# DLRM tower: the last tile gathered by quarters, lookups a period ahead, the last two layers turned

## What was changed

The last tile has 4 hot fields and 28 gathered ones. Its gathers are laid out by quarters: one gather brings 32 samples of 4 fields, so units 0 and 1 complete the first quarter's samples, units 6 and 7 the last quarter's, and the dots of a quarter wait for its units alone. From period 1 on, the lookups 0 to 2 of a tile stand in the period before its own. The tower of the second last tile and the first six dot groups of the last tile stand in the last period, between its units; after it come `d6 d7` and the last tower. The second layer takes the hidden values as the stationary operand, so that samples come out on partitions; bias, ReLU, the product with `W_top3` and the sum over its 256 values are two VectorE instructions, and a tile's output is stored from 128 partitions. Tables and weights are loaded in pieces of at most 2 KB.

```diff
 def schedule(t, n_tiles):
     if t == 0:
         order = "c0 c1 c2 c3 c4 l0 c5 l1 c6 l2 c7 l3 l4"
     elif t == 1:
-        order = "d0 c0 d1 l0 d2 c1 d3 l1 d4 c2 d5 c3 l2 d6 c4 l3 d7 c5 c6 l4 c7"
+        order = "d0 c0 d1 l0 d2 c1 d3 l1 d4 c2 d5 l2 d6 c3 d7 l3 c4 l4 c5 l0+ c6 l1+ l2+ c7"
+    elif t < n_tiles - 1:
+        order = ("c0 d0 f l3 d1 1.0 c1 1.1 d2 l4 d3 1.2 c2 1.3 d4 c3 d5 2.0 d6 2.1 c4 d7 "
+                 "l0+ c5 l1+ c6 l2+ c7")
     elif t == n_tiles - 1:
-        order = ("c0 d0 f l0 c1 d1 1.0 1.1 d2 c2 l1 d3 c3 1.2 1.3 d4 l2 c4 d5 l3 c5 2.0 2.1 d6 "
-                 "l4 c6 d7 3 c7")
-    elif t < n_tiles:
-        order = ("c0 d0 f l0 c1 d1 1.0 1.1 d2 c2 l1 d3 c3 1.2 1.3 d4 c4 l2 d5 c5 2.0 2.1 d6 "
-                 "c6 l3 d7 3 c7 l4")
+        order = ("c0 d0 f l3 d1 1.0 d2 1.1 c1 d3 1.2 d4 1.3 d5 d6 2.0 2.1 d7 c2 c3 f+ d0+ 1.0+ 1.1+ "
+                 "d1+ c4 1.2+ 1.3+ d2+ c5 d3+ 2.0+ 2.1+ d4+ c6 d5+ c7")
     else:
-        order = "d0 f d1 1.0 d2 1.1 d3 1.2 d4 1.3 d5 2.0 d6 2.1 d7 3"
-    return [(x[0], int(x[1:].lstrip(".") or 0)) for x in order.split()]
+        order = "d6 d7"
+    late = {"c": 0, "l": 0, "d": 1, "f": 2, "1": 2, "2": 2}
+    return [(x[0], int(x[1:].strip(".+") or 0), t - late[x[0]] + x.count("+")) for x in order.split()]
...
-    return HOT
+    return HOT - 1 if t == n_tiles - 1 else HOT
...
+def in_quarters(x):
+    by_quarter = x.reshape(QUARTERS, P // QUARTERS, -1, QUARTERS)
+    return by_quarter.transpose(3, 1, 0, 2).reshape(P, -1)
...
-                    sp.dma_start(loaded[j % LOADED][p], rows_of[p]).then_inc(table_landed[j % LOADED], 16)
+                    sp.dma_start(loaded[j % LOADED][p], rows_of[p], max_dma_last_dim=MAX_PIECE).then_inc(table_landed[j % LOADED], 16)
...
-            sp.dma_start(w1_sb[:], w1).then_inc(weights_landed, 16)
+            sp.dma_start(w1_sb[:], w1, max_dma_last_dim=MAX_PIECE).then_inc(weights_landed, 16)
...
+                    sp.dma_start(out[n * P:(n + 1) * P, :].rearrange("(g q) a -> q g a", q=Q), y_all[:, n:n + 1]).then_inc(y_stored, 16)
...
             def dots(n, k):
-                if k == 0:
+                quarter = k * QUARTERS * DG // SQ
+                if k == 0 or n == TILES - 1 and k * DG % (SQ // QUARTERS) == 0:
                     for moved in ring_moved:
-                        pe.wait_ge(moved, uses_before(n + 1))
+                        pe.wait_ge(moved, uses_until(n, quarter))
...
-                    last = pe.matmul(hid2_ps[:, m, :], w2_sb[:, c, m * P:(m + 1) * P], hid1[:, c, :],
-                                     start=(c == 0), stop=(c == C1 - 1))
...
+                for c in range(u * C1 // 2, (u + 1) * C1 // 2):
+                    last = pe.matmul(hid2_ps[:], hid1[:, c, :], w2_sb[:, c, :], start=(c == 0), stop=(c == C1 - 1))
...
-            def layer3(n):
-                pe.wait_ge(hid2_moved, (n + 1) * C2)
-                for c in range(C2):
-                    last = pe.matmul(y_ps, w3_sb[:, c:c + 1], hid2[:, c, :], start=(c == 0), stop=(c == C2 - 1))
-                last.then_inc(y_ready, 1)
...
-            copy(turned[t % 2][:, c, :, slots[0]:slots[-1] + 1],
-                 ring_ps[use % RING][:, c, 0:len(slots), :].rearrange("p f s -> p s f")).then_inc(ring_moved[c], 1)
...
+                quarter = k * QUARTERS // UNITS
+                samples, fields_in = slice(quarter * P // QUARTERS, (quarter + 1) * P // QUARTERS), QUARTERS
...
+            copy(turned[t % 2][:, c, samples, slots[0]:slots[-1] + 1],
+                 ring_ps[use % RING][:, c, 0:len(slots) // fields_in, :].rearrange("p a (f s) -> p s (a f)", f=fields_in)
+                 ).then_inc(ring_moved[c], 1)
...
+            def finish(n):
+                dve.wait_ge(hid2_ready, n + 1)
+                if n == 0:
+                    dve.wait_ge(ends_landed, 32)
+                dve.tensor_tensor(hid2[:], hid2_ps[:], b2_sb[:], ALU.add).then_inc(hid2_moved, 1)
+                dve.wait_ge(hid2_moved, n + 1)
+                dve.scalar_tensor_tensor(hid2[:], hid2[:], 0.0, w3_sb[:], ALU.max, ALU.mult, accum_out=y_all[:, n:n + 1]).then_inc(y_made, 1)
```

More of the change, by code:

```diff
@@ L24, with hots @@
 ROWS = 7
+QUARTERS = 4
+MAX_PIECE = 2048
 HIDDEN = 512
-def hots(t):
-    return HOT
+def hots(t, n_tiles):
+    return HOT - 1 if t == n_tiles - 1 else HOT
 def schedule(t, n_tiles):
@@ L41, in schedule, with units @@
     elif t == 1:
-        order = "d0 c0 d1 l0 d2 c1 d3 l1 d4 c2 d5 c3 l2 d6 c4 l3 d7 c5 c6 l4 c7"
+        order = "d0 c0 d1 l0 d2 c1 d3 l1 d4 c2 d5 l2 d6 c3 d7 l3 c4 l4 c5 l0+ c6 l1+ l2+ c7"
+    elif t < n_tiles - 1:
+        order = ("c0 d0 f l3 d1 1.0 c1 1.1 d2 l4 d3 1.2 c2 1.3 d4 c3 d5 2.0 d6 2.1 c4 d7 "
+                 "l0+ c5 l1+ c6 l2+ c7")
     elif t == n_tiles - 1:
-        order = ("c0 d0 f l0 c1 d1 1.0 1.1 d2 c2 l1 d3 c3 1.2 1.3 d4 l2 c4 d5 l3 c5 2.0 2.1 d6 "
-                 "l4 c6 d7 3 c7")
-    elif t < n_tiles:
-        order = ("c0 d0 f l0 c1 d1 1.0 1.1 d2 c2 l1 d3 c3 1.2 1.3 d4 c4 l2 d5 c5 2.0 2.1 d6 "
-                 "c6 l3 d7 3 c7 l4")
-    else:
-        order = "d0 f d1 1.0 d2 1.1 d3 1.2 d4 1.3 d5 2.0 d6 2.1 d7 3"
-    return [(x[0], int(x[1:].lstrip(".") or 0)) for x in order.split()]
-def units(t, n_fields):
-    h = hots(t)
+        order = ("c0 d0 f l3 d1 1.0 d2 1.1 c1 d3 1.2 d4 1.3 d5 d6 2.0 2.1 d7 c2 c3 f+ d0+ 1.0+ 1.1+ "
+                 "d1+ c4 1.2+ 1.3+ d2+ c5 d3+ 2.0+ 2.1+ d4+ c6 d5+ c7")
+    else:
+        order = "d6 d7"
+    late = {"c": 0, "l": 0, "d": 1, "f": 2, "1": 2, "2": 2}
+    return [(x[0], int(x[1:].strip(".+") or 0), t - late[x[0]] + x.count("+")) for x in order.split()]
+def units(t, n_tiles, n_fields):
+    h = hots(t, n_tiles)
     n = n_fields - h
-    sizes = [n // UNITS + (k < n % UNITS) for k in range(UNITS)]
+    many = UNITS // QUARTERS if t == n_tiles - 1 else UNITS
+    n //= UNITS // many
+    sizes = [n // many + (k < n % many) for k in range(many)] * (UNITS // many)
     return [range(h + sum(sizes[:k]), h + sum(sizes[:k + 1])) for k in range(UNITS)]
@@ L91, in pick_order @@
     return rows[:, :, None], columns[None, None, :]
+def in_quarters(x):
+    by_quarter = x.reshape(QUARTERS, P // QUARTERS, -1, QUARTERS)
+    return by_quarter.transpose(3, 1, 0, 2).reshape(P, -1)
 def lay_out_ids(ids, fields):
     of_tile = ids[:, fields].reshape(-1, P, len(fields))
-    gathered = of_tile.transpose(1, 0, 2).reshape(-1, P)
+    gathered = of_tile.copy()
+    h = hots(len(of_tile) - 1, len(of_tile))
+    gathered[-1, :, h:] = in_quarters(of_tile[-1, :, h:])
+    gathered = gathered.transpose(1, 0, 2).reshape(-1, P)
     looked_up = of_tile[:, :, :HOT].transpose(0, 2, 1).reshape(-1, P)
@@ L103, in first_rows @@
 def first_rows(_, table_rows, fields):
-    begin = np.concatenate([[0], np.cumsum(table_rows)])
-    return np.tile(begin[fields], (P, 1)).astype(np.int32)
+    begin = np.tile(np.concatenate([[0], np.cumsum(table_rows)])[fields], (P, 1))
+    last = begin.copy()
+    last[:, HOT - 1:] = in_quarters(begin[:, HOT - 1:])
+    return np.concatenate([begin, last]).astype(np.int32)
 def dlrm_tower(nc, dense, ids, starts, table, table_rows, fields, w1, b1, w2, b2, w3, out):
@@ L130, in dlrm_tower, with first_use, uses_until @@
     assert all(table_rows[f] == V for f in fields[:HOT])
-    uses = [(t, kind, k) for t in range(TILES) for kind, k in schedule(t, TILES) if kind in "cl"]
+    uses = [(t, kind, k) for period in range(TILES) for kind, k, t in schedule(period, TILES) if kind in "cl"]
     use_no = {use: n for n, use in enumerate(uses)}
+    units_of = [units(t, TILES, N) for t in range(TILES)]
     cold = [(t, k) for t in range(TILES) for k in range(UNITS)]
     cold_no = {unit: n for n, unit in enumerate(cold)}
[L137 to L146, removed]
+    assert all(max(map(len, of_tile)) <= FG and of_tile[-1][-1] == N - 1 for of_tile in units_of)
+    assert sorted(uses) == sorted([(t, "c", k) for t, k in cold]
+                                  + [(t, "l", k) for t in range(TILES) for k in range(hots(t, TILES))])
+    one_hots = [(0, h) for h in range(hots(0, TILES))]
+    one_hots += [(t + 1, k) for t, kind, k in uses if kind == "l" and t + 1 < TILES and k < hots(t + 1, TILES)]
+    def first_use(t):
+        return min(use_no[use] for use in uses if use[0] == t)
+    def uses_until(t, quarter):
+        many = UNITS if t < TILES - 1 else UNITS // QUARTERS * (quarter + 1)
+        return 1 + max(use_no[use] for use in uses if use[0] == t and (use[1] == "l" or use[2] < many))
     def landed_count(n):
-        return 16 * sum(len(units(t, N)[k]) for t, k in cold[n % ROWS:n + 1:ROWS])
-    def fields_of(t, kind, k):
-        return units(t, N)[k] if kind == "c" else range(k, k + 1)
+        return 16 * sum(len(units_of[t][k]) for t, k in cold[n % ROWS:n + 1:ROWS])
     with ExitStack() as ctx:
@@ L168, in dlrm_tower @@
         ids_all = sb("ids_all", [P, TILES, N], I32)
-        starts_sb = sb("starts_sb", [P, N], I32)
```

(144 more changed lines are left out.)

24 lines of the change are left out of this document (4 added, 20 removed).

## The program it belongs to

```python
# 2048 samples, 32 fields, 256 values to a field; tables of 1000, 1250 or 12500 rows
e = jnp.stack([tbl_0[ids[:, 0]], ..., tbl_31[ids[:, 31]]], axis=1)   # 2048 x 32 x 256
dots = jnp.einsum('bnd,bmd->bnm', e, e)
z = dots[:, iu, ju]                       # upper triangle, 496 pairs
h = jnp.concatenate([z, dense_ctx], axis=1)        # 2048 x 512
h = jnp.maximum(h @ W_top1 + b_top1, 0.0)          # 512 -> 512
h = jnp.maximum(h @ W_top2 + b_top2, 0.0)          # 512 -> 256
y = h @ W_top3                                     # 256 -> 1
```

## Baseline

| | |
|---|---|
| median of 3 runs | 592.84 us (592.78 to 593.77) |
| profiled execution | 591.07 us, its span 588.8 us |
| TensorE matmul, busy | 537.7 us (91%) |
| GpSimd, busy | 420.6 us (71%), its gathers 419.8 us |
| VectorE, ScalarE, busy | 286.7 us (49%), 170.6 us (29%) |
| last gather issued | 553.8 us |
| granted TensorE clock | 0.997 of full speed |

### Profiler output for the unedited kernel

One profiled execution on the slowest core, in us unless ns is written; L12 is line 12 of the kernel. 1 busy time (PEld: TensorE's weight loads), 2 busy tenths in 40 slices (PEclk: granted clock), 3 DMA queues, 4 the chain that ended last, 5 costly groups with the idle time before them and its releaser, 6 DMA issues.

```text
span 588.8 us, 29804 instructions
## 1 busy us (share of the span) xinstructions
PE 537.7 (91%) x13793; PEld 503.6 (86%) x13793; DVE 286.7 (49%) x921; ACT 170.6 (29%) x357; POOL 420.6 (71%) x439
## 2 busy tenths in 40 slices
PE   0267999999999999999999999999999999999986
PEld 0256888999999999999989899999889899999975
DVE  3778464453645536363545446454543645362112
ACT  3364122222222232332322232222223222222222
POOL 6778777777777777777777777777777777777500
PEclk9998999999999999999999999999999999999999
DMA  8993433343434434343433434343343434333300
GB/s 206 272 309 95 126 108 109 105 131 107 126 112 109 129 107 132 105 129 111 125 110 110 132 105 129 111 128 106 109 130 105 133 110 126 109 110 108 86 4 1
DMA packets 26900, 70.89 MB, mean 120 GB/s; under 512 B 9877, under 2 KB 10025, under 8 KB 26025
## 3 DMA queue, kind: packets, MB, share of 16 engines
q0 software_dynamic: 20736, 56.65, 34.0%
q1 hardware_dynamic: 6042, 12.36, 7.5%
HBM read 68.97 MB, written 0.01 MB: 117 GB/s over the span
## 4 chain that ended last, share of the span: by engine, by line
PE 65%; POOL 15%; DMA 9%; issue 6%; DVE 4%; ACT 1%; SPq 0%; DVEq 0%
PE ring_ps L362 25%; POOL rows L331 15%; PE ring_ps L349 14%; PE dots_ps L380 12%; DMA rows<-in_table,ids_all 8%; PE feat_ps L401 7%; PE hid_ps L415 4%; DVE parts L504 1%; DVE turned L501 1%; DVE one_hot L494 1%; PE hid_ps L423 1%; PE feat_ps L392 1%; DVE turned L486 1%; DVE squares L515 0%; PE ring_ps L440 0%
## 5 line engine op out<-in xcount | busy, mean ns | idle before, releaser
L331 POOL DMA_INDIRECT rows<-in_table,ids_all x432 | 419.8, 972 | 133.4 <-issue 117.6
L362 PE MATMUL ring_ps<-one_hot,parts 125*128 125x128 bf16 x3840 | 230.4, 220 | 7.3 <-DVE turned L486 7.3
L362 PEld LDWEIGHTS ring_ps<-one_hot,parts 125*128 125x128 bf16 x3840 | 223.4, 99 | 9.3 <-issue 8.3
L486 ACT COPY turned<-ring_ps 128x384 f32<-128x384 f32 (+2 forms) x208 | 108.4, 522 | 341.5 <-PE ring_ps L362 174.8
L486 DVE COPY turned<-ring_ps 128x384 f32<-128x384 f32 (+2 forms) x208 | 107.9, 525 | 202.7 <-PE ring_ps L349 122.6
L494 DVE TENSOR_SCALAR one_hot<-hot_ids,row_no 125x128 bf16<-125x128 int32 (+1 forms) x608 | 133.3, 309 | 63.4 <-PE ring_ps L362 63.4
L349 PE MATMUL ring_ps<-ident,rows 128*128 128x128 f32 x864 | 124.5, 285 | 35.9 <-DMA rows<-in_table,ids_all 35.6
L349 PEld LDWEIGHTS ring_ps<-ident,rows 128*128 128x128 f32 x864 | 95.5, 144 | 45.2 <-DMA rows<-in_table,ids_all 23.3
L380 PE MATMUL dots_ps<-turned 128*32 128x32 f32 x8192 | 106.6, 199 | 3.1 <-DVE turned L486 1.6
L380 PEld LDWEIGHTS dots_ps<-turned 128*32 128x32 f32 x8192 | 89.7, 110 | 22.2 <-issue 7.3
L401 PE MATMUL feat_ps<-feats,w_sb 128*128 128x128 f32 x480 | 60.7, 279 | 0.0
(11 more groups left out here) (36 smaller groups left out, 70.1 us busy)
## 6 DMA issues: line engine op xcount, KB each, us to landing
rows<-in_table,ids_all POOLq DMA_INDIRECT x432
hot_ids<-in_ids SPq DMA_DIRECT2D x16, 320.0 KB
turned<-in_table SPq DMA_DIRECT2D x5, 896.0 KB
w_sb<-in_W_top SPq DMA_DIRECT2D x1, 1024.0 KB, 25.1
turned<-in_table SPq DMA_DIRECT2D x5, 104.0 KB
w_sb<-in_W_top SPq DMA_DIRECT2D x1, 512.0 KB, 7.6
out<-y_row SPq DMA_DIRECT2D x16, 0.5 KB
ids_all<-in_ids SPq DMA_DIRECT2D x1, 240.0 KB, 12.0
```

Of the source, the lines that this page charges most:

```text
L331: pool.indirect_dma_start(rows[n % ROWS][:, a, :], None, table, bass.IndirectOffsetOnAxis(ap=ids_all[:, t, f:f + 1], axis=0),).then_inc(ro ...
L362: last = pe.matmul(ring_ps[use % RING][:, c, 0, :], parts[:, x, h, v, c * P:(c + 1) * P], one_hot[:, v, h, :], start=(v == 0 and x == 0), ...
L486: copy(turned[t % 2][:, c, :, slots[0]:slots[-1] + 1], ring_ps[use % RING][:, c, 0:len(slots), :].rearrange("p f s -> p s f")).then_inc(ri ...
```

## Expected

The prediction took GpSimd's gathers to bound the middle, with TensorE almost level, and TensorE's leftover work to set the end. 13 us saved less 1.3 plus about 2 made 14 us, so 579 us, range 571 to 586.

## Timing with the edit

Run time went up by 8.4%.

The changed kernel takes 643.75 us (637.96 to 646.85) against 592.93 us for the kernel before, measured beside it: a ratio of 1.084, 95% interval 1.0804 to 1.0875. It is 51 us slower, where 14 us less were forecast. The profiled execution took 642.41 us, its span 639.2 us.

What follows compares the result with a forecast made beforehand.

Steps and rivals of the forecast that it cites:

- the stretch behind the last unit: End of kernel, last unit to squares: of some 16 us only its copy and two dot groups remain, about 13 us saved.
- small terms that nearly cancel: Whole kernel: one more gather costs 1.28 us, while first gathers landing sooner save about 2 us.
- the new store: Squares to output: the scattered store may cost again the perhaps half a microsecond that two VectorE instructions save.
- The gathers still set the pace: Middle of the kernel: GpSimd's 27 gathers, about 34 us a tile, pace it; the third layer's 0.4 us saving hardly shows.
- a microsecond of slack a tile: Middle of the kernel: TensorE's own work for a tile is only about a microsecond shorter than the gathers' 34 us.
- find room there: Last period: moved work fits, as lookups 0 to 2, 2.68 us each, went a period earlier and one lookup is dropped.
- the half microsecond that was hoped for: Squares to output, 9.9 us before: the two VectorE instructions save perhaps half a microsecond.
- first gathers that land sooner: Start of kernel: smaller pieces let the first gathers land sooner, 1 to 3 us saved, held with little trust.
- The forecast's own rival: From period 1: 8 us more TensorE work, never caught up, plus VectorE waits: about 595 us; chance of slower 0.04.
- the microsecond a tile of waits on VectorE: In the rival case: added waits on VectorE cost a microsecond a tile, helping give back the 14 us.

## Looking back

### Why the prediction was wrong

The forecast was 579 us: 13 us off the stretch behind the last unit, small terms that nearly cancel, and perhaps half a microsecond for the new store. The kernel took 643.75 us, against 592.93 us before.

**The main cause: the new form of the output store.** The change turns the second layer round, so that a tile's 128 results come out on 128 partitions, and stores them from there as 128 pieces of 4 bytes instead of one row of 512 bytes. With the stores of the first 15 tiles left out the changed kernel took 600.31 us instead of 643.75 us, so these stores account for 43 of the 51 us. Of the 42 us of span between the two runs, 23 are TensorE's idle time without a visible cause and 14 its longer busy time. With such a store added to the kernel before, and waited for by the queue, the time rose from 593.14 to 660.52 us and the same idle time appeared, so it needs nothing of the new schedule. That rise also holds the late loads of hot ids behind the waiting queue, which the changed kernel doesn't have, so it isn't the price of the store alone. With 128 pieces of 512 bytes in its place, in a buffer of their own, the time was 592.38 us. So it is not the number of pieces; their size, or the place they go to, matters.

The step that failed is the price of this store: the forecast had it at the very end alone, at "perhaps half a microsecond", and put the 15 stores in the middle at nothing. It did not ask what they do to the 433 gathers that share the DMA engines with them. In the 8 us after the first store the packets fill the engines' time and the engines move 37 to 80 GB/s instead of about 120; TensorE runs out of work, and its granted clock falls to 0.50 for some microseconds after the idle time. It idled 26.4 us in all for no cause that the profile names, against 0.8 us before. What the engine waited for there is not shown. The Trainium skill, "DMA: Bandwidth & Descriptors" (Specifications), says that a transfer under 512 B is done as a read-modify-write and doesn't reach the line rate; the two runs with 4 and 512 bytes agree, but neither shows that a read-modify-write is the mechanism, or what pieces between the two sizes cost, or whether it matters that the small pieces of a tile share 512 bytes of HBM. The Trainium skill, "Runtime: NRT & Kernel Launch" (Instruction fetch mechanics), says that engines fetch their program in blocks through DMA queues; fetches held up behind a store would look like the idle time seen here. The trace shows that the queue called `instruction`, 107 packets of 16 KB, is held up: in the changed kernel eight of its packets took 2.6 to 6.8 us, each begun 2 to 7 us after a store, while in the kernel before and in every run without scattered stores in the middle none took over 1.7 us after the first 60 us. One packet from 202 to 210 us, in the wake of the store at 200.01 us, had 5.1% of the time of 16 engines, which is 6.5 us; an undisturbed one in 8 us of the kernel before had 0.8%, 1.0 us (both rows: packets, MB, share):

```profile
q8 instruction: 1, 0.02, 5.1%
q8 instruction: 1, 0.02, 0.8%
```

That TensorE stood still for these packets is not shown.

**The last store: mis-sized.** At the end the row of 512 bytes had left the span 1.6 us after its values were made (588.8 less 587.25 us); the 128 pieces kept the queue waiting 7.1 us in the run without middle stores and with the last unit moved ahead, whose span ends 8.1 us after its last VectorE instruction (597.0 less 588.85 us). That is 6.6 us, where half a microsecond was allowed.

**"The gathers still set the pace": this failed too.** Without the middle stores the time was still 600 us, not 579. The forecast had TensorE following the gathers with a microsecond of slack a tile; the kernel before waited for rows only 5.6 us in twelve periods, half a microsecond each. In the run without middle stores and with the last unit ahead of the lookup, TensorE waited for no gathered rows from 133.5 to 543.6 us. It was behind from period 1, which got eight lookups instead of five: the tower's transposes in period 2 begin at 101.26 us, 6.3 us later than at 94.95 us before. It could not catch up, because a tile became no cheaper. The first layer in separate quarters takes 1.09 + 0.89 us where a joined pair took 1.79 us, twice a tile; the second layer takes 2 x 1.06 us where it took 1.79 us; that outweighs the 0.39 us of the third layer. To it come waits of 1.0 us a period on copies that VectorE makes behind a one-hot. So TensorE lost another 0.6 us a period, and when the tower's transposes begin in the last period of gathers it is 14.7 us late (545.15 against 530.50 us).

What was moved into that last period did find room there: from these transposes to the last unit it is 31.6 us, where it was 30.7 us. But TensorE brings its delay along, and the last unit starts at 576.78 instead of 561.19 us. With the middle stores left out, and a third of the lookup products too, the time fell to 588.87 us, below the kernel before, and TensorE waited for rows again. That shows TensorE's load to be the bound and explains 11 of the 21 us between 600 us and the forecast. The other 10 stand in that run's trace: from the last VectorE result to the end it takes 7.0 us more than with the row of 512 bytes, and its last unit begins 3.3 us later than before the change (564.45 against 561.19 us), as its last gather does (557.1 against 553.8 us).

**What held.** In the run without middle stores and with the last unit ahead of the lookup the stretch from the last unit to the squares did shrink, from 16.2 us (561.19 to 577.38) to 2.9 us (576.78 to 579.66): 13.3 us, where 13 were forecast. From the squares to the last VectorE result it was 9.2 us instead of 9.9, the half microsecond that was hoped for. The run's terms add up: 15.6 us later at the last unit, 13.3 and 0.7 saved, 6.6 lost in the last store, in sum 8.2 us, which is 597.0 less 588.8 us of span.

**The smaller terms.** The forecast counted 1 to 3 us for first gathers that land sooner, as tables are loaded in smaller pieces. They did not come: the first gathered rows are transposed from 15.6 us on, at 15.9 us before, and the first lookup begins at 52.75 us, at 52.14 us before. The forecast's own rival, a TensorE that never catches up after period 1, 595 us, was nearer to the 600 us without the stores than the forecast was, and the microsecond a tile of waits on VectorE that it named was there; it left the stores out.

**The other suspect, the order.** At each period's end the dots of the next tile wait until VectorE has made a one-hot and copied the last unit, 2.2 us in the chain. The wait is real, but moving the last unit ahead of the lookup brought some 9 us with the stores and nothing without them (599.62 against 600.31 us), since most of the wait went to the next lookup. It is not the main cause.

### What to carry to other kernels

Before turning a layer so that its result lies across partitions, look at what the store then looks like: a value to a partition makes pieces of 4 bytes, and in this kernel their price was paid by what shared the DMA engines with them, not by a wait for the store. When such a store is put into another kernel as a test, look at what its queue does next: a load behind it comes late too. Work moved into an earlier period is free only if the engine that does it waits there; read that from its waits in that period, and look at whether it can make up a delay afterwards. An engine whose work for a tile is only a microsecond shorter than the pace has no room.

### What the runs showed of the hardware

Storing 128 values of 4 bytes from 128 partitions took 7 to 9 us, also when no gather ran beside it (8.0 and 8.1 us after the last gather, in the kernel before with the scattered store added), and in the 7 us after such a store the gathers' packets took 92 to 102% of the DMA engines' time, at 63 to 64 GB/s over all queues; the store's own packets took 1% of it, so the table of queues shows who was held up and not by whom. The queue `instruction` was held up too, with single packets of 16 KB at up to 6.8 us where about 1 us is usual. Storing 128 pieces of 512 bytes, 128 times as much, took 1.6 to 2.5 us and left the kernel's time as it was. With the stores of the first 15 tiles and a third of the lookup products left out TensorE waited for rows 39.4 us after the first 60 us, and its mean granted clock was 0.956; with these stores alone left out it did not wait for rows there, and the clock was 0.989. Part of what the lighter program saved may have been given back through the clock, which was not measured by itself.
